# Attention row maxima sent to the query stack by two transfers through DRAM, in place of small products and a ScalarE copy

## The edit

The four small products and ScalarE's copy are gone. After GpSimd's split, SyncE stores the two parts of a matrix (128 partitions x 8 float16) to DRAM, each element at its own address, so that they lie there as two rows of 512; a second transfer, issued once the first has landed, reads the two rows into `q_st`. Both are issued by SyncE, among the stack transfers. `nm16` holds the two parts as two groups of four columns now, where they alternated before. The output's transpose, which shares a PSUM bank with the small products before, waits for the other tile's result instead.

```diff
+    max_scratch = nc.dram_tensor("max_scratch", (4, 2, N), F16, kind="Internal").ap()
...
+            def store_max(ii, n):
+                since(sp, max_split, ii * 4 + n + 1)
+                sp.dma_start(max_scratch[n].rearrange("s (t p) -> p (s t)", p=P), nm16[:, (n % 2) * 2 * NT:(n % 2 + 1) * 2 * NT],
+                             allow_slow_non_contiguous=True).then_inc(max_stored[n % 2], 16)
+
+            def stack_max(ii, n):
+                since(sp, max_stored[n % 2], (ii * 2 + n // 2 + 1) * 16)
+                since(sp, scores_t_ready[1], ii * 4 + n - 3)
+                sp.dma_start(q_st[n][3 * QK:3 * QK + 2, :], max_scratch[n]).then_inc(max_stacked[n % 2], 16)
...
                 for u in range(2):
                     i2, u2, a2 = later(ii, u, 2)
                     i3, u3, a3 = later(ii, u, 3)
+                    ahead_max = [(ii, n + 2) if n < 2 else (ii + 1, n - 2) for n in (2 * u, 2 * u + 1)]
+                    more = u == 0 or ahead >= 1
+                    if more:
+                        store_max(*ahead_max[0])
                     if a2 <= ahead:
                         stack(i2, u2, 0)
                     if a3 <= ahead:
                         load_ctx(i3, u3)
+                    if more:
+                        stack_max(*ahead_max[0])
+                        store_max(*ahead_max[1])
+                        stack_max(*ahead_max[1])
                     if a2 <= ahead:
                         stack(i2, u2, 1)
                     if u == 1:
...
-            passes_ahead(sp, attention_pass)
+            for n in range(2):
+                store_max(0, n)
+                stack_max(0, n)
+            for ii in range(PAIRS):
+                attention_pass(ii, min(2, PAIRS - 1 - ii))
...
-                since(pool, max_rows_made, g - 1)
+                since(pool, max_stored[n % 2], (ii * 2 + n // 2) * 16)
                 m = nmx[:, (n % 2) * NT:(n % 2 + 1) * NT]
-                v = nm16[:, (n % 2) * 2 * NT:(n % 2 + 1) * 2 * NT].rearrange("p (t s) -> p t s", s=2)
+                v = nm16[:, (n % 2) * 2 * NT:(n % 2 + 1) * 2 * NT].rearrange("p (s t) -> p t s", s=2)
+                since(pool, max_split, g)
...
-            def maxima_to_rows(ii, n, before):
-                g = ii * 4 + n
-                since(pe, max_split, g + 1)
-                since(pe, max_rows_stacked, g)
-                if before is not None:
-                    since(pe, x1_ready[before[1]], before[0] + 1)
-                for nt in range(NT):
-                    c = (n % 2) * 2 * NT + 2 * nt
-                    last = nc.tensor.matmul(RT[3 * QK:3 * QK + 2, nt * P:(nt + 1) * P], nm16[:, c:c + 2], ident16,
-                                            start=True, stop=True)
-                last.then_inc(max_rows_made, 1)
-
             def scores_less_max(ii, n, half):
                 g = ii * 4 + n
                 if half == 0:
-                    since(pe, max_rows_stacked, g + 1)
+                    since(pe, max_stacked[n % 2], (ii * 2 + n // 2 + 1) * 16)
                     since(pe, exp_ready[1], g)
...
-            def out_transpose(ii, u, rows_done):
+            def out_transpose(ii, u):
                 since(pe, attn_normalised, ii * 4 + 2 * u + 2)
-                since(pe, max_rows_stacked, rows_done)
+                since(pe, x1_ready[1 - u], ii + u)
...
-            def rows_out(ii, n):
-                since(act, max_rows_made, ii * 4 + n + 1)
-                since(act, scores_t_ready[1], ii * 4 + n - 3)
-                r = slice(3 * QK, 3 * QK + 2)
-                nc.scalar.copy(q_st[n][r, :], RT[r, :]).then_inc(max_rows_stacked, 1)
-
```

More of the change, by code:

```diff
@@ L269, in flamingo_block @@
         max_split = sem("max_split")
-        max_rows_made = sem("max_rows_made")
-        max_rows_stacked = sem("max_rows_stacked")
+        max_stored = [sem(f"max_stored{i}") for i in range(2)]
+        max_stacked = [sem(f"max_stacked{i}") for i in range(2)]
         scores_t_ready = [sem(f"scores_t_ready{i}") for i in range(2)]
@@ L813, in attention_pass @@
                     i2b, n2 = (ii, n + 2) if n < 2 else (ii + 1, n - 2)
-                    i1b, n1 = (ii, n + 1) if n < 3 else (ii + 1, 0)
                     ipb, np_ = (ii, n - 1) if n else (ii - 1, 3)
                     more2 = n < 2 or ahead >= 1
-                    more1 = n < 3 or ahead >= 1
                     if more2:
@@ L824, in attention_pass @@
                         product_v(ipb, np_, 0)
[L825 to L831, removed]
                     if more2:
@@ L840, in attention_pass @@
                         if not (first and u == 0):
-                            out_transpose(ip, up, g + 2 if more1 else g + 1)
+                            out_transpose(ip, up)
                     if not (first and n == 0):
@@ L874, in _ @@
             gate_up_weights_back(14, 17)
-            maxima_to_rows(0, 0, None)
             scores(0, 1, 0)
@@ L886, in _ @@
             x1_transpose(5)
-            pe.wait_ge(x1_ready[0], PAIRS)
-            out_transpose(PAIRS - 1, 1, PAIRS * 4)
+            out_transpose(PAIRS - 1, 1)
             for t in range(6, TILES):
@@ L1107, in attention_pass @@
                     i3, u3, a3 = later(ii, u, 3)
-                    i1b, n1 = (ii, n + 1) if n < 3 else (ii + 1, 0)
                     exp(ii, n, 0)
                     p_upper(ii, n, 0)
-                    if n < 3 or ahead >= 1:
-                        rows_out(i1b, n1)
                     if b == 1:
@@ L1151, in _ @@
             gate_up_weights_upper(12, 17)
-            rows_out(0, 0)
             gate_up_weights_upper(17, 22)
```

## The program it belongs to

```python
q = jnp.einsum('oc,bcn->bon', Wq, Q) + bq[None, :, None]      # 32 channels
k = jnp.einsum('oc,bcn->bon', Wk, K) + bk[None, :, None]
v = jnp.einsum('oc,bcn->bon', Wv, V) + bv[None, :, None]      # 64 channels
energy = jnp.einsum('bcn,bcm->bnm', q, k)                     # 512 x 512
attention = jax.nn.softmax(energy, axis=-1)
out = jnp.einsum('bcm,bnm->bcn', v, attention)
return gamma * out + V
...
x = x + jnp.tanh(g_xattn[0]) * _L0_xattn_ref(_layernorm(x, axis=-1), ctx_4096, ctx_4096, ...)
```

## Where the time went without the edit

| | value |
|---|---|
| median of 3 runs | 819.61 us (817.48 to 822.43) |
| profiled execution, its own time | 819.53 us |
| its span in the trace | 817.5 us |
| mean granted TensorE clock | 0.916 |
| PE / PEld busy | 624.4 us (76%) / 356.4 us (44%) |
| DVE busy | 636.1 us (78%) |
| ACT busy | 363.7 us (44%) |
| POOL busy | 327.8 us (40%) |
| transfers | 35,827 packets, 55.93 MB |

### Profiler output for the unedited kernel

The page is one execution under the profiler, slowest core; times in us unless marked ns, Lnnn a source line. Parts: engine busy times, 40 slices in busy tenths (PEclk is TensorE's granted clock), DMA queues, the critical chain, the costliest instruction groups (busy, mean ns, idle before and its releaser), DMA issues.

```text
span 817.5 us, 13657 instructions
## 1 busy us (share of the span) xinstructions
PE 624.4 (76%) x4488; PEld 356.4 (44%) x4488; DVE 636.1 (78%) x1227; ACT 363.7 (44%) x459; POOL 327.8 (40%) x332
## 2 busy tenths in 40 slices
PE   0650067888888888654799999999999259999997
PEld 0540044455454545443355555555555134444443
DVE  0899869678787878787678878878885789999990
ACT  0562167898988888852211121121121124333331
POOL 6945521455555555421312112112110256666631
PEclk9885579899999999895799999999999769999999
DMA  5843651122222121146200000000000001111111
GB/s 152 344 173 135 211 187 52 34 75 67 71 66 81 57 81 58 35 130 206 69 35 1 0 0 0 0 0 0 1 26 1 0 0 53 51 64 51 51 53 65
DMA packets 35827, 55.93 MB, mean 68 GB/s; under 512 B 6240, under 2 KB 20576, under 8 KB 35280
## 3 DMA queue, kind: packets, MB, share of 16 engines
q1 hardware_dynamic: 31648, 37.19, 14.0%
q0 software_dynamic: 4144, 18.29, 6.3%
HBM read 30.94 MB, written 18.22 MB: 60 GB/s over the span
## 4 chain that ended last, share of the span: by engine, by line
DVE 46%; PE 27%; issue 12%; ACT 7%; DMA 3%; POOL 2%; DVEq 1%; SPq 1%; POOLq 0%; ACTq 0%
PE PS L928 19%; DVE H L1372 4%; DVE XG L1661 3%; DVE XG L1662 3%; DVE mixed L1346 3%; DVE XG L1264 2%; DVE H L1268 2%; DVE mixed L1697 2%; PE PS L747 2%; ACT H L1094 2%; DVE w_gu L1300 1%; DVE H L1365 1%; POOL w_down L475 1%; ACT H L1066 1%; DVE H L1279 1%
## 5 line engine op out<-in xcount | busy, mean ns | idle before, releaser
L928 PE MATMUL PS<-w_gu,mixed 128*128 128x464 f16 (+1 forms) x1152 | 230.1, 359 | 5.6 <-DVE mixed L1565 4.6
L928 PEld LDWEIGHTS PS<-w_gu,mixed 128*128 128x128 f16 x1152 | 112.4, 98 | 115.1 <-issue 8.8
L980 PE MATMUL PS<-w_down,qa_all 128*128 128x512 f16 (+1 forms) x352 | 105.4, 381 | 0.0
L512 POOL TENSOR_TENSOR H<-H 128x1024 f16<-128x1024 f32 x32 | 78.5, 2452 | 57.4 <-ACT H L1100 56.7
L1346 DVE TENSOR_REDUCE mixed<-PS 128x2 f32<-128x1024 f32 x64 | 78.0, 1218 | 9.1 <-PE PS L747 4.2
L571 POOL TENSOR_TENSOR qa_all<-qa_all,a_blk 128x512 f32<-128x512 f32 x16 | 16.9, 1057 | 156.1 <-DVE qa_all L1486 156.1
L1174 ACT ACTIVATE mixed<-PS,sc 128x464 f32<-128x464 f32 (+1 forms) x48 | 30.6, 637 | 105.4 <-PE PS L928 105.4
L1094 ACT ACTIVATE H<-PS 128x1024 f32<-128x1024 f32 x64 | 65.7, 1026 | 19.4 <-PE PS L772 18.1
L1572 DVE SCALAR_TENSOR_TENSOR H<-PS,sc,mixed 128x464 f32 (+3 forms) x48 | 33.3, 694 | 45.2 <-ACT mixed L1174 45.0
L1100 ACT CAST H<-H 128x1024 f16<-128x1024 f32 x64 | 66.9, 1046 | 1.5
L980 PE MATMUL PS<-w_down,mixed 128*128 128x512 f16 (+1 forms) x176 | 66.9, 380 | 0.0
(11 more groups left out here) (184 smaller groups left out, 1198.5 us busy)
## 6 DMA issues: line engine op xcount, KB each, us to landing
H<-XG SPq DMA_DIRECT2D x192, 32.0 KB, 1.8
wt_scratch<-H SPq DMA_DIRECT2D x10, 512.0 KB, 2.7
H<-in_x SPq DMA_DIRECT2D x16, 256.0 KB, 5.1
qa_all<-in_ctx_in SPq DMA_DIRECT2D x16, 256.0 KB, 2.7
x_scratch<-H SPq DMA_DIRECT2D x16, 256.0 KB, 2.0
xt_scratch<-H SPq DMA_DIRECT2D x16, 256.0 KB, 3.0
xg<-x_scratch SPq DMA_DIRECT2D x16, 256.0 KB, 2.7
out_y<-xg SPq DMA_DIRECT2D x16, 256.0 KB, 2.1
```

Of the source, the lines that this page charges most:

```text
L512: nc.gpsimd.tensor_tensor(p_lo[slot], p32[half], p_hi[slot], ALU.subtract).then_inc(p_lower_ready[half], 1)
L928: last = nc.tensor.matmul(PS[:, 2 * w + slot, 0:w_n], a[u][:, jt * P:(jt + 1) * P], b[:, cc:cc + w_n], start=(k == 0), stop=(k == 3 * NT - 1))
L980: last = nc.tensor.matmul(PS[:, 6 + u, :], a[u][0:r, it * P:(it + 1) * P], b[0:r, it * N:(it + 1) * N], start=(k == 0), stop=(k == 3 * IT ...
```

## A guess before measuring

The prediction took SyncE's queue to bound each attention tile, at 18.6 us against 13.25. Over 15 tiles that adds 80 us to 819.6, giving 900; it predicted 898 us, range 845 to 965.

## Measured

Slower: a run takes 41.6% more time than it did.

The kernel after the change takes 1159.97 us (median of 4 runs, 1157.92 to 1162.49), beside 818.65 us before (median of 4); the ratio is 1.4159 (95% interval 1.4103 to 1.4216). Its profiled execution spans 1155.8 us, 338.3 more than before.

The account below looks back on a forecast made before the run.

Parts of the forecast that it names:

- which sum sets the tile: Attention, SyncE's queue per tile: two stores of 6.5 us, two row transfers of 0.6, six stacks 4.0, result store 0.4: 18.6 us.
- the two ends given with it: Whole-kernel times for other store landings in attention: a store of 4.5 us gives about 850 us, one of 9 about 970.
- the term for the store: Two-byte store in attention, twice per tile: 3.7 us of packets, 1.8 small transfer, about 1 issue and slow writes; 6.5 us.
- The way to faster that was named: Attention: store landing in about 3 us, queue under the tile's 12.1 to 13.2, ScalarE copies gone: about 805 us; chance 0.04.

## Afterwards

### Why the prediction was wrong

The prediction was 898 us (845 to 965), slower with a chance of 0.93. The direction held, and the size was far off: 1160 us.

**What held: which sum sets the tile.** The prediction said that SyncE's queue would bound each tile of attention, since the second transfer waits in it for the first to land: two landings, two row transfers, six stacks and a store. Measured over one tile, that is 15.06 + 0.30 + 14.55 + 0.30 + 3.69 + 0.62 us and the gaps between, 34.6 us; no other engine was busy over 15.8 us of it. For short stores the sum is too low: with the pieces 8 bytes apart and a landing of 4.6 us it gives 14.8 us a tile, and that kernel took 16.1 (868.43 us in all). Nor do the two ends given with it come out of it: stores of 4.5 and 9 us make 840 and 975 by the same sum, where it said 850 and 970.

**What failed: the term for the store.** It was put at 6.5 us from issue to landing, from 58 ns a packet (64 packets on each of 16 engines), a small transfer's 1.8 us, and about 1 us for issue and two-byte writes that no measured row stood behind. It took 14.7 us in the median of 32 stores (13.5 to 16.5, from the store's issue to that of the row transfer behind it). Twice 8.2 us over 15 tiles is 246 us. The other 15.7 us are the first tile's: its store has nothing to hide behind, and attention's first exponential starts at 158.8 us instead of 143.1, which the sum left out. 898 + 246 + 16 is 1160, the time measured; that it meets to the microsecond is partly luck, since the sum makes a tile 35.0 us, and the mean of all was 33.8.

**The main cause**, shown: each store's 1,024 two-byte writes lie side by side in DRAM, and it lands only after 14.7 us, twice a tile in SyncE's queue. With the same values stored in pieces of 16 bytes (the rows then come out in another order), and every wait and the queue's order as they are, the store lands in 1.9 us and the kernel takes 830.2 us, 1.6% over before; 330 of the 341 us are gone. It is not the number of pieces: the same 1,024 written into SBUF land in 2.6 us (835.52 us), and half of them in DRAM still take about 14 (1136.48 us). Nor is it a write of two bytes by itself: 512 bytes apart in DRAM, 1,024 of them land in 2.8 us (838.7 us), 8 bytes apart in 4.6 us (868.43 us). The four kernels named last leave out some or all of the maxima, and all five scale the exponential's argument; its length stays at 1.02 us. Whether writes as close in SBUF would be slow was not tried.

**Why the estimate couldn't see it.** It was built from the time of packets, and that isn't where the time is. The packets added took at most 21 ns each; in the trace all pieces of a store pass in 2.6 us, and then no packet moves for 12 us until it lands. The Trainium skill's "DMA: Bandwidth & Descriptors" (Specifications) says that pieces under 512 bytes make the engine read, modify and write. That fits writes which hold each other up where they share a block, and which don't when each has 512 bytes to itself; no run here shows the reading itself, so the mechanism stays an inference. Nor does that rule alone set the time: pieces of 16 bytes side by side are under 512 bytes too, and 128 of them land in 1.9 us. The same page (Rules for kernel authors) says that a last dimension that isn't contiguous becomes one descriptor for each element, and the trace agrees: 33,408 packets more for 32 stores of 1,024.

**The way to faster that was named** was a store of about 3 us, with 805 us. Its condition came true in three kernels: with pieces of 16 bytes (1.9 us), into SBUF (2.6 us) and 512 bytes apart (2.8 us). They took 830 to 839 us. The ScalarE copies of 0.58 us had gone there too, and that gained nothing: with the store at 1.9 us a tile took 13.9 us on average, where before it took 13.3, and the first exponential came 3.7 us late. In that kernel's trace a row transfer goes out 5.1 us after its store, behind six stack transfers and a load, and TensorE's second products sat idle 17.2 us in all until rows arrived; before, they waited for no transfer. A run that only moves the row transfer ahead was not made, so that the queue's order makes up this 1.6% is read from the trace and not shown by an experiment.

**Rival causes.** Waiting in order turns a slow store into a slow tile, but issuing both stores before either is waited for gave only 1095.63 us, 64 us less. Two such stores out at once hardly overlap: in six pairs the second was issued 5.9 to 8.0 us after the first and landed 11.4 to 13.5 us after it. The transfers of the two rows took 6.96 and 11.59 us beside a slow store. TensorE's granted clock in attention was 0.69 on average, where it was 0.97 before (0.50 is its level of 1.2 GHz, 1.00 that of 2.4), after the engine stood idle for most of each tile, and its busy time rose from 624.4 to 679.4 us although 128 products had gone. The tile's length is the queue's sum, in which no product stands, so that was a consequence.

### What to carry to other kernels

Cost a scattered store by its time to landing and by what waits for it, not by bytes or by the packets' time: 2 KB in two-byte pieces side by side in DRAM took 14.7 us, the same 2 KB in 16-byte pieces 1.9 us. If values must go out in small pieces, put whole runs of a partition together in DRAM, where the reader can take the other order, or keep the pieces apart (2.8 us at 512 bytes; reading them back was not measured). And a transfer that waits in a shared queue for an earlier one to land puts that landing into the queue's time, which can pay only while the queue's sum stays under the stage's period. Here it didn't pay even then: with a store of 1.9 us the kernel took 830.2 us, where before it took 816.48.

### What the runs showed of the hardware

- A store's landing can come 12 us after its last packet: packets from 358.7 to 361.3 us, none until it landed at 373.3.
- Two-byte writes into DRAM hold each other up when they lie close: 1,024 of them landed in 14.7 us at 2 bytes apart, 4.6 us at 8 bytes, 2.8 us at 512 bytes; 512 of them at 2 bytes took 14.0 us (medians).
- Two such stores out at once land one after the other: in six pairs issued 5.9 to 8.0 us apart, the landings came 11.4 to 13.5 us apart. Half of the pieces took nearly as long as all of them, which a cost per piece doesn't explain, and two stores to different 2 KB landed one after the other, which a cost shared by close neighbours alone doesn't explain. The law stays open.
- Transfers beside such a store land late as well. Row transfers took 6.96 and 11.59 us instead of about 1.8. The six stack transfers issued right behind a store at 343.81 us let their product start at 359.55 us, 15.7 us later; before, it was 5.0 us, from 307.75 to 312.78 (timeline of the kernel after the change):

```profile
359.55 1.03 PE L771 MATMUL PS<-H 96*128 96x512 f16 x2 [8.35 <-DMA H<-XG]
```
